# LSTM recurrence: the order of the low and high matmuls of the four gates

## The diff under test

TensorE takes the same 36 matmuls in each step, in another order. Before: the low parts of f, g and i, the wait for `h_second`, the high parts of f, g and i, then low and high of o. After: the low parts of f and g, the wait for `h_second`, the high parts of f and g, then low and high of i, then low and high of o. VectorE's and ScalarE's instructions are unchanged.

```diff
                         e.wait_ge(h_first, t + 1)
-                        for n in range(3):
+                        low(0)
+                        low(1)
+                        e.wait_ge(h_second, t + 1)
+                        high(0)
+                        high(1)
+                        for n in (2, 3):
                             low(n)
-                        e.wait_ge(h_second, t + 1)
-                        for n in range(3):
                             high(n)
-                        low(3)
-                        high(3)
```

## The computation

```python
def _lstm(x, W_ih, W_hh, b_ih, b_hh):
    x_proj = jnp.einsum('btd,gd->btg', x, W_ih) + b_ih + b_hh
    ...
    def step(carry, xp):
        h, c = carry
        gates = xp + h @ W_hh.T
        i, f, g, o = jnp.split(gates, 4, axis=-1)
        c = jax.nn.sigmoid(f) * c + jax.nn.sigmoid(i) * jnp.tanh(g)
        h = jax.nn.sigmoid(o) * jnp.tanh(c)
        return ((h, c), h)
    _, hs = jax.lax.scan(step, (h0, c0), jnp.swapaxes(x_proj, 0, 1))
```

## Where the time went without the edit

| | before |
|---|---|
| time, median of 3 runs | 18204.72 us (18203.03 to 18208.23) |
| profiled execution, time | 18215.9 us |
| its span | 18213.9 us |
| TensorE matmul busy (PE) | 12288.6 us, 67% of the span |
| TensorE weight load busy (PEld) | 9643.9 us, 53% |
| VectorE busy (DVE) | 10678.6 us, 59% |
| ScalarE busy (ACT) | 7129.9 us, 39% |
| granted TensorE clock, 8000 to 8100 us | 0.50 |

### Its profile

How to read it: one execution, slowest core, us unless ns; L and a number is a source line. 1 busy time by engine, 2 the same in 40 slices (tenths; PEclk the granted TensorE clock), 3 DMA queues, 4 the chain that set the end, 5 groups by cost and what they waited for, 6 DMA issues and landing times. The chain is left out here.

```text
span 18213.9 us, 642467 instructions
## 1 busy us (share of the span) xinstructions
PE 12288.6 (67%) x239756; PEld 9643.9 (53%) x239809; DVE 10678.6 (59%) x66370; ACT 7129.9 (39%) x37521; POOL 3462.9 (19%) x3746
## 2 busy tenths in 40 slices
PE   1129988577777777777777777777777777645566
PEld 0003355366666666666666666666666666423354
DVE  6218877655555555555555555555555555654453
ACT  0029933244444444444444444444444444210011
POOL 4777777300000000000000000000000000027722
PEclk9999988755555555555555555555555555567778
DMA  1000033200000000000000000000000000013412
GB/s 28 10 5 2 2 92 101 56 3 3 3 3 3 3 3 3 3 3 3 3 3 3 3 3 3 3 3 3 3 3 3 3 3 3 2 52 105 105 69 84
DMA packets 217642, 361.70 MB, mean 20 GB/s; under 512 B 94508, under 2 KB 151808, under 8 KB 214018
## 3 DMA queue, kind: packets, MB, share of 16 engines
q0 software_dynamic: 141456, 251.78, 5.6%
q1 hardware_dynamic: 58066, 57.37, 1.0%
q10 hardware_dynamic: 15264, 13.90, 0.2%
HBM read 272.13 MB, written 50.67 MB: 18 GB/s over the span
## 5 line engine op out<-in xcount | busy, mean ns | idle before, releaser
L933 PE MATMUL bank<-h_parts,w_lo 128*128 128x1 f16 x100000 | 4525.9, 166 | 1676.5 <-DVE h_parts L1049 1676.5
L1037 DVE TENSOR_REDUCE gate_in<-bank 128x2 f32<-128x10 f32 x25000 | 3387.4, 166 | 2708.0 <-PE bank L939 2708.0
L933 PEld LDWEIGHTS bank<-h_parts,w_lo 128*128 128x128 f16 x100000 | 3634.1, 105 | 2256.1 <-DVE h_parts L1049 2211.6
L939 PE MATMUL bank<-h_parts,w_hi 128*128 128x2 f16 x100000 | 4204.2, 166 | 0.0
L865 ACT ACTIVATE sig_f<-gate_in 128x2 f32<-128x2 f32 x6250 | 1270.6, 203 | 6100.3 <-DVE gate_in L1037 6100.3
L939 PEld LDWEIGHTS bank<-h_parts,w_hi 128*128 128x128 f16 x100000 | 3633.3, 104 | 0.0
L947 PE MATMUL bank<-xp,ident_b 128*128 128x6 bf16 x25000 | 1741.6, 178 | 1659.7 <-DVE gate_in L1037 1470.6
L947 PEld LDWEIGHTS bank<-xp,ident_b 128*128 128x128 bf16 x25000 | 1241.8, 109 | 2317.6 <-DVE gate_in L1037 2141.9
L913 POOL COPY B<-h_rows 128x256 f32 (+1 forms) x49 | 19.4, 396 | 12098.2 <-DVE h_rows L1050 12098.2
L1049 DVE TENSOR_TENSOR h_parts<-sig_o,tan_c 128x2 f16<-128x2 f32 x6250 | 1029.9, 165 | 1685.4 <-ACT tan_c L873 1685.4
L871 ACT ACTIVATE sig_o<-gate_in 128x2 f32<-128x2 f32 x6250 | 1268.9, 203 | 573.9
(11 more groups left out here) (326 smaller groups left out, 14170.6 us busy)
## 6 DMA issues: line engine op xcount, KB each, us to landing
xe<-dispatched SPq DMA_DIRECT2D x106, 128.0 KB, 2.0
expert_out<-yb ACTq DMA_DIRECT2D x106, 128.0 KB, 1.9
ar_e<-ar_table,SE POOLq DMA_INDIRECT x832
rows<-gat_table,SE POOLq DMA_INDIRECT x832
fe<-feat_table,SE POOLq DMA_INDIRECT x832
sorted_edges<-B POOLq DMA_INDIRECT x782, 2.1
gat_table<-hrow SPq DMA_DIRECT2D x49, 130.0 KB, 1.9
feat_table<-B SPq DMA_DIRECT2D x1, 6272.0 KB, 19.7
```

Of the source, the lines that this page charges most:

```text
L933: m(bG[n][:, h * SUMS:h * SUMS + 1], w_lo[:, k, n * KD + h, :], h_parts[:, k, 0:1], start=False, stop=False, skip_group_check=True)
L939: ins = m(bG[n][:, h * SUMS:h * SUMS + 2], w_hi[:, k, n * KD + h, :], h_parts[:, k, :], start=False, stop=k == KD - 1, skip_group_check=True)
L1037: v.tensor_reduce(gate_in[:, n, :], bG[n][:, 0:KD * SUMS].rearrange("p (h c) -> p h c", c=SUMS), AX.X, ALU.add).then_inc(summed[n], 1)
```

## Timing with the edit

Change in run time: +1.8%.

| | before | after |
|---|---|---|
| time, median | 18204.18 us (18203.03 to 18208.23, 4 runs) | 18532.54 us (18525.95 to 18538.51, 4 runs) |
| ratio to before, 95% interval | | 1.0180 (1.0162 to 1.0198) |
| profiled execution's span | 18213.9 us | 18536.4 us |
| PE busy | 12288.6 us | 12617.9 us |

What follows compares the result with a forecast made beforehand. The prediction took gate i's last matmul, ahead of its sigmoid and the scan, to bound each LSTM step. A TensorE stand of 0.055 to 0.065 us times 6250 steps adds 340 to 410 us: 18570 us, range 18430 to 18690.

Steps and rivals of the forecast that it cites:

- The cause of the loss: TensorE before the high matmuls: eight lows (0.21 us) end before the second h column is released, so TensorE stands about 0.06 us.
- What bounds a step: Scan in each LSTM step: it waits for gate i's sigmoid, its last input; when gates' last matmuls are issued sets the cost.
- The row that the prediction cites for it: Profile rows of the kernel before, cited for the scan waiting for gate i's sigmoid as the last of its inputs.
- The slot of 0.027 us: TensorE's low weight loads in the kernel before: 12 take 0.32 us, so one slot is 0.027 us.
- What f and g win: Gates f and g: complete about 0.04 to 0.05 us earlier, but wasted because the scan also needs gate i.
- Gate o: Gate o in each step: also 0.06 us later, but its sum has room behind VectorE's work for the cell.
- The size: Whole recurrence: 0.055 to 0.065 us a step times 6250 steps is 340 to 410 us slower.
- The other side: Sums and ScalarE's series from f on set the pace: chain 0.045 us earlier, about 17925 us; faster by over 0.2%: 0.10.

## Afterwards

### Why the prediction was right

The prediction was 18570 us (18430 to 18690), slower; 18532.54 us was measured. The main cause of the 328 us is that in every one of the 6250 steps TensorE waits 0.053 us for the second column of h, ahead of all of gate i's matmuls with h, and gate i's sigmoid is what the step's end waits for.

**The cause of the loss.** The prediction said that eight low matmuls (0.21 us) are over before the second column of h is there, while twelve (0.32 us) are not, and that gate i has 24 matmuls up to its end in either order, so that the wait comes on top. This held. Over all steps of the changed kernel the first high load comes 0.266 us after the first low one, and the eight slots end at 0.213. With the changed order and the wait taken away (the second column written to a tile that nothing reads, so that the low part of h is left out), the kernel took 18214.30 us, and the kernel before 18209.36 us beside it: the same within 0.12%. The old order without the wait took 18214.46 us, so there the wait was free. With three memsets ahead of the second column, which make it 0.04 us later, the changed order took 18790.54 us and the old one 18221.83 us. So it is the wait that costs, not the order.

**What bounds a step.** The prediction said that the scan waits for gate i's sigmoid and that the moment of gate i's last matmul sets the step. This held: with gate o's four low matmuls moved ahead of gate i, and TensorE not waiting at all, the kernel took 18840.04 us, 0.101 us a step more than the kernel before. The row that the prediction cites for it is a weak sign, since its idle time ahead of the scan is 10.6 us in 6250 steps. VectorE was still on the sum of gate o there. The starts show it better: in both kernels the scan begins 0.03 us after the sigmoid of gate i has ended.

**The slot of 0.027 us.** The prediction took it from twelve loads in 0.32 us. The trace keeps it in every kernel, for matmuls of one column and of two: eight loads in 0.22 us without the wait, twelve in 0.32. So an order could be priced here by counting matmuls. The granted clock was 0.50, the 1.2 GHz level. By the Trainium skill, "TensorE: Matmul & The Clock Gate", section "Back-to-back issue gap", a matmul of 1 to 64 columns has an issue floor of about 25 ns at the full clock. The 27 ns of this trace, at half the clock, are close to it; no run here has this stage at the full clock.

**What f and g win.** The prediction said that their results come 0.04 to 0.05 us earlier and that this is waste. Gate f's sum started 0.05 us earlier, at 0.58 us from the first low load and not at 0.63. With the wait taken away it started at 0.53, and the time was still that of before.

**Gate o.** The prediction said that gate o is 0.06 us later too, but that its sum has room behind VectorE's work for the cell. Its matmuls are later, but its sum starts 1.11 us after the first low load (8003.39 less 8002.28) and not 1.15 (8003.49 less 8002.34). So the sum is earlier: VectorE takes it right after the product of the cell and the forget gate, and that is earlier with gate f. Its sigmoid ends at 8003.79 us, 0.26 us before the multiply that needs it (8004.05). It holds up nothing: the tanh of the new cell starts 0.03 us after the scan's end in both kernels. That o costs nothing was right.

**The size.** This term was taken too large. The wait was put at 0.055 to 0.065 us a step, from a second column that releases the high loads 0.28 us after the first low one; the mean over all steps is 0.266, and the step grew by 0.053 us. Two roundings in single rows make the difference: the second column was taken to be complete at 0.22 us and is at 0.214, and its way to TensorE was taken as 0.06 us and is 0.052. 0.053 x 6250 is 330 us, and 328 was measured, below the 340 to 410 us of the sum. A hundredth of a microsecond in a chain of 6250 steps is 63 us.

**The other side.** The prediction gave 17925 us for the case that the series of sums and sigmoids from f on sets the pace. That is refuted by the run with the changed order and no wait, where f and g were 0.10 us earlier than before and nothing was gained.

### What to carry to other kernels

In a recurrence that waits for several gates, price an order of matmuls by the slot in which the last operand of the joining instruction is complete, not by the first result or by TensorE's idle time. Ahead of a wait for a late operand put as much work as the wait lasts, taken from what the critical gate needs anyway: in this kernel work of another gate filled the wait too, and cost its slots on the path (0.101 us a step). A wait that is free in one order can become the price of another, so look at how much room it had (0.32 against 0.27 us here) before moving work across it.

### What the runs showed of the hardware that was not expected

- Three short instructions of VectorE cost nothing in its wait for its own result. With three memsets of one element a partition between the multiply to h and the subtraction, they took 0.07 us together, though one alone is recorded with 0.059 us; the subtraction behind them started no later, and the kernel took 18529.41 us, as the changed kernel did.
- The subtraction that makes the second column is recorded with 0.16 to 0.17 us when it comes after an empty wait, and with 0.10 us right behind three memsets of 64 elements. The high loads follow 0.05 us after its recorded end in both cases. So three memsets that cover 0.26 us made the second column only 0.04 us later; why the record is shorter is not shown.
- TensorE's wait for the second column shows as no idle time of its own. The weight load's record is 0.1 us long while loads are 0.027 us apart, so a gap of 0.05 us between two loads stays hidden under it; only the distance of the starts tells.
